# Seven MLP pairs projected down in stage 1, in two groups kept in SBUF, with sixteen MLP units among the transposes

### What does this kernel compute?

```python
def layer(x):                       # x: [8, 2048, 1024], one sequence for each core
    xn = layernorm(x)
    # recurrent branch: k, v, r are projections of xn mixed with the token before
    xx = shift_by_one_token(xn)
    k, v = (xn*mk + xx*(1-mk)) @ Wk.T, (xn*mv + xx*(1-mv)) @ Wv.T
    sr = sigmoid((xn*mr + xx*(1-mr)) @ Wr.T)
    s = (sr * wkv_scan(-exp(time_decay), time_first, k, v)) @ Wo.T
    # feed-forward branch: a gated MLP, and experts fetched by product keys
    q = xn @ Wq.T                   # 4 heads, two halves each, against 128 keys a half
    scores, indices = top8_of_pairs(top8(q0 . keys0), top8(q1 . keys1))   # 32 experts a token
    w = silu(sum(xn * down_embed[indices])) * softmax(scores)
    experts = sum(w * up_embed[indices])          # tables of 16384 x 1024, f32
    mlp = (silu(xn @ Wg.T) * (xn @ Wu.T)) @ Wd.T  # 4096 inner channels
    return x + s * silu(mlp + experts)
```

### Which lines change?

- Seven pairs instead of five are projected down in stage 1, in two groups: pairs 0 to 4 as before, then pairs 5 and 6, whose units first add the result so far with an identity matmul (10 matmuls a unit). The result stays in `h_a` in SBUF; its store to memory and the 16 loads in stage 2 are gone, and stage 2 projects 18 inner groups, not 22.
- The first 16 MLP units (pairs 0 and 1) run in the head: one after each tile's transposes from the sixth tile on, then five more. Their weights are loaded first, twelve x tiles may be in flight instead of eight, and the three mixes and the first k projection come behind all transposes. The loop has 4 units a step, 6 in the last eight steps.
- The pacing of the table cast counts units anew. In two of the three mixes at a block's end DVE and ACT do an MLP unit halfway.
- In stage 2 the odd products are written in place instead of into two buffers of their own; the ninth slot lies in the memory of `xn_all`, and the first two x tiles are loaded at the start of stage 2 rather than within stage 1.

```diff
-NPA = 5
-NICA = 2 * NPA
-NICB = NIC - NICA
+NPA, NPA2 = 5, 7
+NPRO = 16
+NICA, NICA2 = 2 * NPA, 2 * (NPA2 - NPA)
+NICB = NIC - 2 * NPA2
...
-B_SLOT = [A_WR + i * 4096 for i in range(NSLOT)]
+B_SLOT = [A_WR + i * 4096 for i in range(8)] + [A_XN]
...
-    d_ya = nc.dram_tensor("ya_scr", [NT, 128, D], BF16, kind="Internal").ap()
...
-    xin = [f32(A_WDA + i * 4096, 1024) for i in range(4)] + [f32(A_MIX + 8192 + i * 4096, 1024) for i in range(4)]
-    x_at = (0, 1, 2, 3, 4, 5, 6, 7, 0, 1, 2, 3, 6, 7, 0, 1)
+    xin = [f32(A_WDA + i * 4096, 1024) for i in range(4)] + [f32(A_MIX + i * 4096, 1024) for i in range(4)]
+    xin += [f32(A_ZB + i * 4096, 1024) for i in range(4)]
+    x_at = tuple(range(12)) + (0, 1, 2, 3)
...
     order = []
-    for i in range(4 * NPAIR):
+    for i in (0, 4, 1, 5, 2, 6, 3, 7) + tuple(range(8, 4 * NPAIR)):
         order += [("mlp", i, 0), ("mlp", i, 1)]
-        if NPA * 4 - 3 <= i < NPA * 4 + NB:
-            k = i - (NPA * 4 - 3)
-            first = (0, 2, 4, 8, 8, 10, 12, 16)
-            order += [("down", t, 0) for t in range(first[k], first[k + 1] if k < 6 else 16)]
+        first = (0, 3, 6, 9, 13, 16)
+        k = i - (4 * NPA - 3)
+        if 0 <= k < 5:
+            order += [("down", t, 0) for t in range(first[k], first[k + 1])]
+        k = i - (4 * NPA2 - 3)
+        if 0 <= k < NB:
+            order += [("down", t, 1) for t in range(4 * k, 4 * k + 4)]
...
     def units(u):
-        return range(9 * u // 2, 9 * (u + 1) // 2)
+        first = NPRO + 4 * u + 2 * max(0, u - 24)
+        return range(first, first + (4 if u < 24 else 6))
...
     def sync_prog(e):
...
-        for t in range(8):
+        for t in range(12):
             load_x(t)
...
-        e.wait_ge(pe_q, 4 * NB)
-        load_xt(0)
-        load_xt(1)
...
-        load_xt(2)
-        load_xt(3)
-        e.dma_start(out=yat, in_=d_ya[0]).then_inc(ld_ya, 16)
+        for t in range(4):
+            load_xt(t)
         load_rw(0)
...
     def gpsimd_prog(e):
...
+        for c in range(8):
+            load_gu(c)
         for m in range(KC):
             e.dma_start(out=wk_m[m], in_=d_wk[m]).then_inc(ld_wk[m], 16)
...
-        for c in range(8):
-            load_gu(c)
         n = 0
         for pair in range(2, NPAIR):
             end = at["mlp", 4 * (pair - 2) + 3, 1] + 1
-            while n < 2 + 83 * end // 45:
+            while n < 2 + 9 * max(0, 8 * (pair - 1) - NPRO) // 4:
                 cast_tab(n)
                 n += 1
             e.wait_ge(pe_u, end)
...
+            if pair == 7:
+                for c in range(NICA2):
+                    e.dma_start(out=wda2[c], in_=d_wd[NICA + c]).then_inc(ld_wda2[c], 16)
...
+                if n == 8:
+                    e.wait_ge(pe_q, 4 * NB)
+                    e.wait_ge(pe_u, NUN)
...
     def tensor_prog(e):
...
+                if j:
+                    if s == 0:
+                        e.wait_ge(ac_sg, at["down", i, 0] + 1)
+                        e.wait_ge(dv_h1, at["down", i, 0] + 1)
+                    e.matmul(ps[n % 2], c_identb[:], ya_part(i, s), start=True, stop=False)
+                for ic in chunks:
...
         for t in range(NT):
             transposes(t)
-            if t == 13:
-                k_unit(0)
+            if t >= 5:
+                mlp_unit(t - 5)
+        for n in range(11, NPRO):
+            mlp_unit(n)
+        k_unit(0)
         v_unit(0)
...
-                            e.wait_ge(ld_ya, 16 * (t + 1))
...
-                                mm = e.matmul(ps_e[t % 3][:, ts(n, 512)], c_identb[:], yat[:, ts(n, 512)],
+                                e.matmul(ps_e[t % 3][:, ts(n, 512)], c_identb[:], ya_part(t, n),
...
     def vector_prog(e):
...
-        def mix(i, b, done):
+        def mix(i, b, done, between=None):
             out = (mix_k, mix_v, mix_r)[i]
             for c in range(KC):
+                if c == 4 and between is not None:
+                    hidden(between)
...
-            if p == 3:
-                mix(0, 0, dv_mixk)
-            if p == 5:
-                mix(1, 0, dv_mixv)
+            for n in (2 * p - 7, 2 * p - 6):
+                if n >= 0:
+                    hidden(n)
+        for i in range(2):
+            e.memset(zbuf[i][:, :, 0:1], 0.0)
+        for i, done in ((0, dv_mixk), (1, dv_mixv), (2, dv_mixr)):
+            hidden(9 + 2 * i)
+            hidden(10 + 2 * i)
+            mix(i, 0, done)
+        hidden(15)
         step_s(0)
-        mix(2, 0, dv_mixr)
...
             if b + 1 < NB and m == 5:
-                mix(0, b + 1, dv_mixk)
+                mix(0, b + 1, dv_mixk, units(u + 1)[0])
             if b + 1 < NB and m == 6:
-                mix(1, b + 1, dv_mixv)
+                mix(1, b + 1, dv_mixv, units(u + 1)[0])
...
-                    q = n_prod(n)
-                    if q >= 2:
-                        e.wait_ge(ac_dots, q - 1)
-                    e.tensor_tensor(out=pdot[q % 2], in0=gslot[slot][:, 0:1024], in1=xnl,
+                    e.tensor_tensor(out=gslot[slot][:, 0:1024], in0=gslot[slot][:, 0:1024], in1=xnl,
                                     op=ALU.mult).then_inc(dv_prod, 1)
...
     def scalar_prog(e):
...
-        def store_ya(n):
-            if n >= 0 and order[n][0] == "down":
-                t = order[n][1]
-                e.wait_ge(ac_sg, n + 1)
-                e.wait_ge(dv_h1, n + 1)
-                e.dma_start(out=d_ya[t], in_=h_a[t // 4][:, t % 4, 0:8, :].rearrange("p c n -> p (c n)")
-                            ).then_inc(st_ya[t // 4], 16)
...
-        def load_ya(t):
-            e.wait_ge(pe_ya, t)
-            e.dma_start(out=yat, in_=d_ya[t]).then_inc(ld_ya, 16)
```

More of the change, by code:

```diff
@@ L52 @@
 A_KEYS = A_TK + 4096
+A_SM = A_KEYS + 2048
 B_RWT = A_WDA + 16384
 B_XNL = B_RWT + 2048
-B_SLOT = [A_WR + i * 4096 for i in range(NSLOT)]
-B_PD = A_WR + NSLOT * 4096
-B_XT = A_WQ
-B_WD = A_XN
+B_SLOT = [A_WR + i * 4096 for i in range(8)] + [A_XN]
+B_WD = A_XN + 4096
 B_DG = B_WD + NICB * 2048
-B_YT = B_DG + 1024
-B_XT2 = B_YT + 2048
-B_OT = B_XT2 + 2 * 4096
+B_XT = B_DG + 1024
+B_OT = B_XT + 4 * 4096
 B_WO = B_OT + 4096
-assert B_XNL + 2048 <= A_WK and B_PD + 2 * 2048 <= A_WQ and A_WQ + 8192 <= A_XN and B_DG >= A_GU
-A_END = max(A_KEYS + 2048, B_WO + KC * 2048)
+assert B_XNL + 2048 <= A_WK and B_DG >= A_GU and B_WO >= A_SR
+A_END = max(A_SM + 776, B_WO + KC * 2048)
 def ts(i, n=128):
@@ L110, in build @@
     c_identb = alloc("c_identb", [128, 128], BF16)
-    c_vec = alloc("c_vec", [128, 72], F32)
     c_iota = alloc("c_iota", [128, 8], F32)
     c_eps = alloc("c_eps", [128, 1], F32)
[L114 to L119, removed]
     mv = alloc("mv", [128, 32], F32)
@@ L137, in u32 @@
         return ar_u[:, off // 4:off // 4 + n]
-    xin = [f32(A_WDA + i * 4096, 1024) for i in range(4)] + [f32(A_MIX + 8192 + i * 4096, 1024) for i in range(4)]
-    x_at = (0, 1, 2, 3, 4, 5, 6, 7, 0, 1, 2, 3, 6, 7, 0, 1)
+    c_vec = f32(A_SM, 72)
+    vec3 = f32(A_SM + 288, 48)
+    out3 = f32(A_SM + 480, 6)
+    kmax = f32(A_SM + 504, 2)
+    efac = f32(A_SM + 512, 2)
+    carry = f32(A_SM + 520, 16)
+    st6 = f32(A_SM + 584, 48)
+    xin = [f32(A_WDA + i * 4096, 1024) for i in range(4)] + [f32(A_MIX + i * 4096, 1024) for i in range(4)]
+    xin += [f32(A_ZB + i * 4096, 1024) for i in range(4)]
+    x_at = tuple(range(12)) + (0, 1, 2, 3)
     wk_m = [b16(A_WK + m * 2048, 1024) for m in range(KC)]
@@ L144, in build @@
     wq_m = [b16(A_WQ + m * 2048, 1024) for m in range(4)]
-    mix_k, mix_v, mix_r = (b16(A_MIX + i * 8192, 4096) for i in range(3))
+    mix_r, mix_v, mix_k = (b16(A_MIX + i * 8192, 4096) for i in range(3))
     xn_all = b16(A_XN, KC * XS).rearrange("p (c s) -> p c s", c=KC)
@@ L154, in build @@
     wda = [b16(A_WDA + i * 2048, 1024) for i in range(NICA)]
+    wda2 = [b16(A_WDA + 8192 + i * 2048, 1024) for i in range(NICA2)]
     late = [("k", 0), ("k", 1), ("v", 0), ("k", 2), ("v", 1), ("k", 3), ("v", 2), ("k", 4),
@@ L158, in home, with h_place @@
     def home(pair, b):
[L159 to L165, removed]
-        return (A_WK if w == "k" else A_WV) + m * 2048
-    h_b = [[b16(home(p, b), 1024).rearrange("p (t a n) -> p t a n", t=4, a=2) for b in range(NB)]
-           for p in range(NPA, NPAIR)]
+        if pair in (6, 8):
+            return A_WDA + b * 2048
+        if pair == 9:
+            return A_WDA + 8192 + b * 2048
+        if pair == 10:
+            return A_WQ + b * 2048
+        if pair == 15:
+            return A_MIX + 16384 + b * 2048
+        w, m = late[4 * (pair - 11) + b]
+        return (A_WK if w == "k" else A_WV) + m * 2048
+    def h_place(pair, b):
+        if pair < NPA:
+            return h_a[b][:, :, 2 * pair:2 * pair + 2, :]
+        if pair in (5, 7):
+            return h_a[b][:, :, 8:10, :]
+        return b16(home(pair, b), 1024).rearrange("p (t a n) -> p t a n", t=4, a=2)
+    h1 = [[h_place(p, b) for b in range(NB)] for p in range(NPAIR)]
     xnt = [b16(A_WDA + 16384 + i * 2048, 1024) for i in range(2)]
```

(140 more changed lines are left out.)

### Where does the old version spend its time?

The page is one execution under the profiler, slowest core; times in us unless marked ns, Lnnn a source line. Parts: engine busy times, 40 slices in busy tenths (PEclk is TensorE's granted clock), DMA queues, the critical chain, the costliest instruction groups (busy, mean ns, idle before and its releaser), DMA issues.

```text
span 1823.0 us, 23410 instructions; the slowest of 8 cores (1808.0 to 1823.0 us)
## 1 busy us (share of the span) xinstructions
PE 1336.9 (73%) x5536; PEld 517.6 (28%) x5536; DVE 1232.6 (68%) x2843; ACT 810.9 (44%) x1618; POOL 797.1 (44%) x908
## 2 busy tenths in 40 slices
PE   1599979998899889997433666677666766666656
PEld 1344434443344334443000112122121322212211
DVE  6656775666766775666444777677777777767776
ACT  3534454444544553444322444444444444444444
POOL 3222221212222222122644666666676656667664
PEclk9999999999999999999555787887888988889998
DMA  9999999999999999999999999999999999999998
GB/s 229 176 104 124 129 125 127 146 123 143 125 107 124 122 117 138 120 121 165 253 267 267 316 321 325 311 320 317 311 330 324 327 324 324 320 324 325 311 322 280
DMA packets 152453, 413.93 MB, mean 227 GB/s; under 512 B 16384, under 2 KB 24576, under 8 KB 152320
## 3 DMA queue, kind: packets, MB, share of 16 engines
q0 software_dynamic: 129760, 370.47, 92.1%
q1 hardware_dynamic: 9504, 29.63, 4.7%
q10 hardware_dynamic: 13056, 12.34, 2.4%
HBM read 497.57 MB, written 83.89 MB: 319 GB/s over the span
## 4 chain that ended last, share of the span: by engine, by line
PE 35%; DMA 32%; DVE 13%; issue 12%; ACT 5%; POOL 2%; DVEq 1%; ACTq 0%; POOLq 0%
DMA arena<-tabb,expi 31%; PE ps_b L494 10%; PE ps_c L494 8%; PE ps_a L494 4%; PE ps_d L494 3%; PE ps_b L571 2%; PE ps_c L571 2%; DVE arena L963 2%; ACT arena L1151 2%; PE ps_d L649 1%; POOL arena L474 1%; PE ps_a L649 1%; DMA arena<-wgS 1%; DVE arena L745 1%; PE ps_b L649 1%
## 5 line engine op out<-in xcount | busy, mean ns | idle before, releaser
L474 POOL DMA_INDIRECT arena<-tabb,expi x512 | 590.0, 1152 | 360.6 <-PE ps_a L649 106.8
L963 DVE SCALAR_TENSOR_TENSOR arena<-arena 128x1024 bf16<-128x1024 bf16 x256 | 313.7, 1225 | 169.6 <-DMA arena<-tabb,expi 168.8
L1151 ACT ACTIVATE arena<-arena 128x1024 bf16<-128x1024 bf16 x256 | 270.8, 1058 | 312.0 <-DVE arena L970 312.0
L494 PE MATMUL ps_b<-arena 128*128 128x512 bf16 x1024 | 250.8, 388 | 42.9 <-DVE arena L867 37.2
L649 PE MATMUL ps_a<-arena 128*128 128x512 bf16 x384 | 143.4, 466 | 151.4 <-DVE arena L924 150.7
L494 PE MATMUL ps_c<-arena 128*128 128x512 bf16 x1024 | 244.0, 381 | 0.0
L970 DVE TENSOR_TENSOR arena<-arena 128x1024 bf16<-128x1024 bf16 x256 | 176.5, 689 | 95.0 <-DMA arena<-tabb,expi 93.4
L649 PE MATMUL ps_d<-arena 128*128 128x512 bf16 x320 | 120.9, 471 | 126.5 <-DVE arena L924 125.5
L867 DVE TENSOR_TENSOR arena<-arena,ps_c 128x512 bf16<-128x512 bf16 x128 | 85.9, 683 | 186.6 <-PE ps_c L494 154.6
L1156 ACT ACTIVATE wfin<-dots 128x1 f32<-128x1 f32 x512 | 101.0, 204 | 226.1 <-DVE arena L963 201.0
L413 POOL DMA_DIRECT2D tabb<-upE x128 | 66.3, 518 | 290.5 <-DMA tabb<-upE 278.5
(11 more groups left out here) (120 smaller groups left out, 1681.6 us busy)
## 6 DMA issues: line engine op xcount, KB each, us to landing
tabb<-downE POOLq DMA_DIRECT2D x128, 256.0 KB, 15.0
tabb<-upE POOLq DMA_DIRECT2D x128, 256.0 KB, 15.3
arena<-x_nat SPq DMA_DIRECT2D x32, 512.0 KB, 10.0
arena<-wgS POOLq DMA_DIRECT2D x32, 256.0 KB, 15.6
arena<-wuS POOLq DMA_DIRECT2D x32, 256.0 KB, 16.8
arena<-wdT POOLq DMA_DIRECT2D x32, 256.0 KB, 19.1
arena<-tabb,expi POOLq DMA_INDIRECT x512, 10.6
out_nat<-arena SPq DMA_DIRECT2D x15, 512.0 KB, 8.6
```

Source lines behind the costliest of these rows:

```text
L474: e.indirect_dma_start(out=gslot[n % NSLOT], out_offset=None, in_=d_tabb, in_offset=IndirectOffsetOnAxis(ap=expi[:, n:n + 1], axis=0)).the ...
L494: mm = e.matmul(out, w[:, ts(kc)], rhs(kc), start=(kc == 0), stop=(kc == KC - 1))
L963: e.scalar_tensor_tensor(out=gslot[slot][:, 0:1024], in0=gslot[slot][:, 0:1024], scalar=1.0, in1=xnl, op0=ALU.mult, op1=ALU.mult, accum_ou ...
L1151: e.activation(out=pdot[q % 2], in_=pdot[q % 2], func=AF.Copy, accum_out=dots[:, g:g + 1]).then_inc(ac_dots, 1)
```

### How fast was the old version?

| | us |
|---|---|
| Median of 3 runs (1822.23 to 1829.24) | 1824.37 |
| The profiled execution, its own time | 1824.57 |
| Its span, slowest core (the eight: 1808.0 to 1823.0) | 1823.0 |
| PE busy | 1336.9 (73%) |
| DVE busy | 1232.6 (68%) |
| ACT busy | 810.9 (44%) |
| POOL (GpSimd) busy | 797.1 (44%) |

### Faster or slower?

New time over old: 1.0564, so slower.

The changed kernel takes 1928.03 us (median of 4 runs), the kernel before 1826.8 us beside it: ratio 1.0564, 95% interval 1.0525 to 1.0603. It is slower by about 100 us, where 1814 us was forecast. One run of each kernel was slow (2009.06 and 1865.11 us; in the first, the granted clock of cores 0 to 3 was 0.79 to 0.82, that of the others 0.86 to 0.87) and is left out of the ratio.

The account below looks back on a forecast made before the run. Stage 1 was taken as limited by PE and by the table cast on the transfer engines, stage 2 by transfers. The terms, +6 us for the cast's end and -16 us for stage 2, gave -10 us: 1814 us, range 1796 to 1836.

Parts of the forecast that it names:

- term of +6 us for the end of the table cast: Stage 1: despite a pause of some 20 us, the cast ends 6 us later, and the first gather with it.
- one of -16 us for stage 2: Stage 2, bound by transfers: 5.2 MB fewer at 323 GB/s save 16 us.
- less waiting for PE: Stage 1, GpSimd queue: one reason the cast, despite its pause, was to end only 6 us later.
- The strongest way to a slower end: Cast in stage 1: its pause passes through whole, first gather 25 us later, time 1834 us; chance of slower 0.24.
- the loop would start 28 us later: Head: added units delay the loop's start from 76.49 us to near 106 us, an estimate.
- 21 from 96 fewer matmuls: Stage 1 loop: sixteen units leave, sixteen shorter ones enter, 96 x 0.215 = 21 us less PE work.
- 12 from the unit placed inside the mixes: Stage 1 loop: PE's 37.2 us of waits for the product look like the mixes; a unit there may save 12 us.
- four weight loads of 512 KB that go: Stage 2: part of the 5.2 MB saved, beside 16 loads of 256 KB, less two x tiles gained.
- the product buffers were off the path: Stage 2: removing the product buffers was given no effect on the time.

### Why was the prediction wrong?

The prediction was 1814 us, with a term of +6 us for the end of the table cast and one of -16 us for stage 2. The second had the right sign and nearly the right size; the first gather, which follows the cast, came 132 us later, not 6.

**The main cause: the new pacing of the table cast.** The cast rewrites both expert tables in 256 pieces, and the gathers of stage 2 start only when all have landed. GpSimd issues cast pieces and weight loads from one program, in order: a number of pieces, a wait for PE to finish a pair, the next pair's weights. The kernel before counted all units of the loop, 83 pieces for 45. The changed kernel counts 18 pieces for a pair's 8 MLP units, and nothing for the down units, of which there are now 32 instead of 16. While those ran the pieces were spent and the queue stood still, 73.00, 46.66 and 43.01 us at the weights of pairs 7, 8 and 9. The weights of pair 8 went out at the same moment in both kernels (482.77 us before, 482.65 us after), but by the two rules 134 pieces had been issued by then before and 92 after. From 300 to 700 us the transfer engines lay idle for 126 us, where before they had none to spare (share 1.01 to 1.05), and on the same cores the first gather came 136 us later. With the pace taken from all units again, a change of one line, the idle time was 46 us and the kernel took 1850.9 instead of 1928.0 us: about 77 of 100 us.

**The step that failed** is the term of +6 us for the end of the cast. I read that GpSimd waited 278.5 us for one kind of cast piece and 47.1 us for PE, concluded that the cast ran at its own limit, and carried this over to the changed kernel as "less waiting for PE". The diff replaces the rule that made those 47.1 us. I looked at the rule only where it starts, the pause in the head, and took the slope as given. The first gather came about 132 us later in the median of the cores, not 6.

**The strongest way to a slower end** (the pause in the head passes through whole, 25 us) named the cast, but the wrong pause. With sixteen pieces issued in the head instead of two, the kernel took 1927.4 us, no less: the pieces held the weights behind them back by 30 us, PE stood still meanwhile, and the later pauses ended some 25 us later.

**The slow phase then fed back into PE.** The last pair's weights went out at 866.53 us, 77 us later than before; what stood ahead of them in GpSimd's program was cast pieces, not a wait for PE. PE waited 18.77 us for them, and ended stage 1 58 us later than before (29 us with the pace mended). One row of the kernel before, then two of the changed one:

```profile
789.22 0.56 POOL L417 DMA_DIRECT2D arena<-wgS  x1
```

```profile
866.53 0.56 POOL L407 DMA_DIRECT2D arena<-wgS  x1
...
884.94 3.17 PE L490 MATMUL ps_b<-arena 128*128 128x512 bf16 x8 [18.77 <-DMA arena<-wgS]
```

**The head was estimated rightly, the loop not.** I forecast that the loop would start 28 us later; it did so by 31 us (first r projection at 107.50 instead of 76.49 us; 105.89 us with the pace mended). For that I expected 33 us back, 21 from 96 fewer matmuls and 12 from the unit placed inside the mixes. With the pace mended PE ended stage 1 29 us later, so the loop gave back about 2 us. The r projection that opens the last block of tokens and the last MLP matmuls, in the kernel before and then in the one with the pace mended:

```profile
677.24 1.89 PE L494 MATMUL ps_d<-arena 128*128 128x512 bf16 x8
...
854.41 1.90 PE L494 MATMUL ps_c<-arena 128*128 128x512 bf16 x8
```

```profile
661.13 1.89 PE L490 MATMUL ps_d<-arena 128*128 128x512 bf16 x8
...
880.90 1.90 PE L490 MATMUL ps_c<-arena 128*128 128x512 bf16 x8
```

From the first r projection (76.49 and 105.89 us) to that of the last block the loop took 600.8 us before and 555.2 us with the pace mended, 46 us less; the last eight steps, with 6 units each, took 43 us more (854.41 - 677.24 = 177 against 880.90 - 661.13 = 220). Over the whole loop PE's busy time fell by 15 us (722.3 to 707.3 us), where 21 was forecast, and its idle time rose by 12 us (57.6 to 69.6 us), where it was to fall by 12. PE's waits from 137 to 700 us show what became of the unit inside the mixes, before and then with the pace mended:

```profile
PE ps_b L494 <- DVE arena L867: 29.0, 11, 5.0
PE ps_a L494 <- ACT efac L1037: 5.1, 4, 1.6
...
PE ps_d L549 <- ACT arena L1092: 3.5, 3, 1.8
```

```profile
PE ps_a L490 <- ACT arena L1078: 15.1, 4, 6.1
PE ps_b L490 <- DVE arena L876: 12.8, 11, 2.2
PE ps_d L545 <- ACT arena L1102: 12.1, 3, 4.9
```

PE's wait for the product on DVE fell by 16 us (29.0 to 12.8), as hoped. But its wait for ACT rose by 19 us: for the exponentials of the scan (5.1 to 15.1 us) and for the sigmoid of r (3.5 to 12.1 us). So the steps around a block's end, where the mixes lie, did not shrink with 4 units instead of 4 or 5: two in a row take 27.3 and 31.0 us in the mended kernel (236.44 to 263.75 to 294.70 us) and 26.1 and 30.6 us before (217.76 to 243.84 to 274.42 us). That ACT came late because of the unit placed between its mixes would fit these rows; it was not tried.

**Stage 2: -16 us forecast, -18 to -24 us measured.** From the first dot product to the end it took 956.3 us before, 932.8 us in the changed kernel and 937.9 us with the pace mended. The sign was right, the closeness in part luck: the forecast counted four weight loads of 512 KB that go, but the trace lists them at 256 KB each, so 4.2 MB go and not 5.2, some 13 us at 323 GB/s. The stretch from the first dot product to the end on core 0 agrees with that: 956.3 us at 312 GB/s are 298 MB before, 933.7 us at 315 GB/s are 294 MB after. The rest, 5 to 11 us, goes with the slightly higher rate, for which no run has the cause; the dropped transfers were not tried alone either. That the product buffers were off the path was right: in place in the kernel before, they gave a ratio of 0.9985 (0.9948 to 1.0023).

**What remains when the cast is out of the way** is slower than before by 1.2% (0.8 to 1.6%) with the pace mended. There the first dot product is 41 us late by the cores' medians, and 18 us come back in stage 2. With the cast still further ahead the transfer engines had no idle time left from 300 to 700 us, the first gather waited 49.94 us for PE, and the ratio stayed at 1.0139 (1.0019 to 1.026). Then PE's late end of stage 1, and the x tile that is now loaded behind it (DVE waited 4.58 us for it), set the first dot product. Which part of the head, of the mixes or of the second down group would have to go for PE to be on time was not tried.

### What carries over to other kernels?

When a diff changes a rule that meters one engine's work by another's progress, tabulate both rules at a few common events (here: pieces issued by the weights of pair 8, 134 against 92) before reading anything from the waits of the kernel before; those waits belong to the old rule. A meter must count all the work that takes time, not one kind of it. What a pause of a background stream costs is read from the idle time of the transfer engines, not from the wait of the engine that issues it. Filling idle PE time in a head does not help if the work makes the head longer and the loop's steps don't shrink in return: here the loop started 31 us later and gave back about 2.

### What did the runs show of the hardware?

A transfer stream that already kept all engines busy did not catch up after a pause. The cast pieces came 2 to 3 us apart on average before and after the pauses. The time in which the transfer engines lay idle between 300 and 700 us came back, to within 10 us, as the delay of the first gather: 126 us idle and 136 us late in the changed kernel, 46 us idle and 40 us late with the pace mended.

A pause in issuing is shorter at the transfer engines than at the issuer, because pieces are still in flight. With the pace mended GpSimd waited 161.4 us for PE at the weight loads, in eleven waits of which one was 40.1 us and the others at most 20.1, and the engines lay idle for 46 us; a piece took about 15 us from issue to landing (the median, before and after). After the pause of 73 us in the changed kernel six pieces went out at once, and the seventh waited 12.02 us.

Four more x tiles in flight and another order of GpSimd's loads hardly moved the head: the transposes of tiles 4 and 5 began at 30.06 instead of 31.31 us. The Trainium skill, page "DMA: Bandwidth & Descriptors", section "Issuing engines are not separate DMA queues", says that transfers of all issuing engines run on the same 16 DMA engines and interleave. The head of this case is in keeping with it: the DMA share was 0.97 before and 0.98 after in its first 46 us, so that more transfers in flight found little idle time to use.
